# Scores and weighing in two blocks of 128 small matmuls a batch, with the output projection in one block between the score blocks

## The chip, the cores and the metric

The kernel runs on one core of one Trainium2 chip. The metric is the device time of one execution, in microseconds. TensorE (PE) does the matmuls, VectorE (DVE) and ScalarE (ACT) read its results from PSUM, GpSimd (POOL) works on SBUF alone and issues the indirect DMAs, SyncE (SP) issues the other DMAs. Each engine runs its own list of instructions in order and waits on semaphores for the others.

## What is computed

A block of a Flamingo-like model on 8 batches of 256 tokens of width 256: cross attention in which each token attends over its own 16 heads (the scores of a token are a 16 x 16 matrix), then a mixture of 8 experts, two of them for each token.

```python
q = (query @ Wq.T + bq).reshape(b, s, 16, 64)      # k, v likewise, from the context
scores = jnp.einsum('bshd,bsgd->bshg', q, k) * inv_sqrt_dk
attn = jax.nn.softmax(scores, axis=-1)
out = jnp.einsum('bshg,bsgd->bshd', attn, v)
out = jnp.transpose(out, (0, 2, 1, 3)).reshape(b, -1, 16 * 64)
return out @ Wo.T + bo
...
x = x + jnp.tanh(g_xattn[0]) * attention(layernorm(x), ctx_1024)
x = x + jnp.tanh(g_ffn[0]) * experts(layernorm(x))   # top 2 of 8: silu(x @ w_gate.T) * (x @ w_up.T) @ w_down.T
```

## The kernel before

Two phases follow one another. In the first, a batch at a time is attended over, while the projections of the next batch and the routing of the batch before are worked into the same instruction lists; the rows of each token are scattered to regions by expert in DRAM. In the second, 39 tiles of 128 rows go through their experts. The change is in the first phase alone.

Each engine has a function `body(b, left)`, its list for one batch. Batches 0, 1, 6 and 7 are written out, 2 to 5 run in a hardware loop (`batches`, line 305). `first` is batch 0, `last` is batch 7. `ahead(...)` stands for work on batch b + 1: it does nothing in the last.

TensorE's list for one batch is in lines 729 to 768. Its units:

- `scores(b, n)` (line 620), n = 0 to 3: 64 small matmuls each, 64 rows by 32 columns of the array and 64 columns moved, into the two PSUM banks `ps`, of which 256 of 512 columns are used. VectorE's `masked(b, n)` (line 1096) adds the mask and takes each row's minimum in 8 instructions, ScalarE's `exps` makes the exponentials, VectorE's `inverse` the reciprocal of the sums, POOL's `normal` (line 1469) multiplies, VectorE's `turned` (line 1110) transposes by 32 x 32 blocks.
- `weigh(b, n)` (line 640): 64 small matmuls, 32 rows by 64 columns, of the turned weights with the values `v_g`, into the four banks `po`, of which 128 columns are used. VectorE's `result(b, n)` (line 1163) copies them out in two parts, high and low, for the output projection.
- `project(b + 1, units)` (line 580): units q0 to q3 and k0 to k3 of 12 matmuls of 256 columns, v0 to v3 of 6 matmuls of 512. ScalarE copies out q0, q2, k0, k2, k3; VectorE q1, q3, k1 and v0 to v3 (`copy_out`, lines 862 and 1075).
- `project_out(b - 1, t)` (line 705), t = 0, 1: 24 matmuls of 256 columns each; VectorE's `residual(b - 1, t)` (line 1118) reads them out and adds the input. In the last batch `project_last(n)` (line 717) does the projection of that batch in four parts.
- `turn_tokens(b + 1)` (line 611): 4 transposes; ScalarE's `tokens_out` and VectorE's `tokens_lo` read them out.
- `route_a(b - 1)` (line 666), 4 transposes of the normalised rows that VectorE's `norm_2` and `normed_2` (lines 1134 and 1138) make of the residual; `route_b` (line 680), 8 matmuls for the router's logits; `route_c` (line 694), the ranks within an expert. VectorE's `largest` and `choices` (lines 1182 and 1202) follow the logits, `gates_of` and `places` (lines 1214 and 1227) run two batches later.

All units but scores and weigh share two PSUM banks, `pj`. The list `USES` (line 358) gives the order of their uses: a unit's place in it, even or odd, is its bank, 0 or 1. `free_for` (line 380) makes TensorE wait until every earlier use of that bank has been read out and released. Most are released by the one copy that reads them; `turned` (the result of route_a) is released by ScalarE's route_a copy (line 884), `logits` by VectorE at the start of `largest` (line 1188), `tokens` by `tokens_lo`, `rank` in `places`. The order on TensorE, the banks in `USES` and VectorE's list (lines 1243 to 1296) are written out by hand and have to agree.

SP's list for a batch (line 477) loads the inputs, sends each pair of k chunks to the other half of the partitions as soon as it is copied out (`keys_to_other_half`, line 452; `scores(b + 1, 0)` waits for it), and sends the values through DRAM (`values_out`, `values_in`; `weigh(b + 1, 0)` waits for them).

## Time and profile before

| | us |
|---|---|
| median of 3 runs (lowest to highest) | 565.46 (565.46 to 574.03) |
| the profiled execution, whole | 565.69 |
| the profiled execution, its span | 563.8 |

| engine | busy us | share of the span | instructions |
|---|---|---|---|
| PE | 488.3 | 87% | 6772 |
| PE weight loads | 427.7 | 76% | 6773 |
| DVE | 390.1 | 69% | 1333 |
| ACT | 266.3 | 47% | 816 |
| POOL | 192.2 | 34% | 153 |

The span runs from the first to the last instruction; 1.89 us of the execution lie around it. Busy shares are means over stages with different limits, so they are read by batch. Batches begin where their first score matmul starts: batch 0 at 33.4 us, 1 at 65.6, 2 at 101.65, 3 at 142.25, 4 at 179.06, 5 at 215.91, 6 at 252.11, 7 at 287.95; the first matmul of the experts starts at 354.6. A matmul's end is modelled, so a block is measured from its first start to the start of what follows. A bracket behind a row is the engine's idle time ahead of it, with the instruction that ended the idle time.

### The profile page before, as it was taken

The numbers are of one execution on the slowest core, as the hardware profiler recorded it, in microseconds if no ns is written. First come the engines' busy times: TensorE is split into PE (matmuls) and PEld (weight loads), VectorE is DVE, ScalarE is ACT, GpSimd is POOL, SyncE is SP. The second block draws the span as 40 slices with busy tenths as digits, with TensorE's granted clock in tenths as the row PEclk, the third lists the DMA queues.
The fourth block names the chain that finished last, engine by engine and source line by source line (L and its number), as shares of the span: only waits on it lengthen the run. The fifth ranks groups of instructions, "written<-read, shape, count | busy, mean of one in ns | idle before, by whom it ended". The sixth has DMA issues, their size and how long they took to land.

```text
span 563.8 us, 18991 instructions
## 1 busy us (share of the span) xinstructions
PE 488.3 (87%) x6772; PEld 427.7 (76%) x6773; DVE 390.1 (69%) x1333; ACT 266.3 (47%) x816; POOL 192.2 (34%) x153
## 2 busy tenths in 40 slices
PE   2978999899999999999994840899999999999991
PEld 1957888788888888888983740688888888888881
DVE  6765668577687786877867787467667666676661
ACT  3755374272562744626546341445544455444440
POOL 4443122352341421524229542033332333322332
PEclk9999999899999999999996675799999999999997
DMA  8656566443424625244455574443323332333321
GB/s 290 201 171 202 152 185 193 143 123 100 163 84 139 186 58 184 93 123 145 150 171 168 196 276 155 142 94 57 52 46 55 56 56 49 51 49 56 56 33 23
DMA packets 38495, 69.47 MB, mean 123 GB/s; under 512 B 4656, under 2 KB 22832, under 8 KB 36912
## 3 DMA queue, kind: packets, MB, share of 16 engines
q1 hardware_dynamic: 31168, 58.95, 33.8%
q0 software_dynamic: 7152, 9.34, 9.9%
q10 hardware_dynamic: 128, 0.53, 0.4%
q8 instruction: 31, 0.51, 0.4%
q14 instruction: 16, 0.13, 0.1%
HBM read 38.62 MB, written 22.86 MB: 109 GB/s over the span
## 4 chain that ended last, share of the span: by engine, by line
PE 74%; DVE 11%; issue 6%; DMA 3%; POOL 2%; ACT 1%; SPq 1%; POOLq 0%; DVEq 0%; ACTq 0%
PE pj L799 19%; PE pj L606 14%; PE po L829 10%; PE pj L597 7%; PE pj L713 6%; PE ps L634 4%; PE po L653 4%; PE ps L821 4%; PE ps L791 2%; DVE soft L1101 1%; DVE q_n L1090 1%; PE pj L690 1%; DVE toks L1143 1%; DVE soft_t L1115 1%; DMA expert_rows<-toks,place 1%
## 5 line engine op out<-in xcount | busy, mean ns | idle before, releaser
L799 PE MATMUL pj<-gu,xg_t 128*128 x468 | 127.5, 410 | 1.1 <-DVE xg_t L1410 1.1
L1550 POOL DMA_INDIRECT out<-y,w_out x39 | 60.7, 1556 | 151.5 <-DVE y L1397 135.0
L879 ACT ACTIVATE soft<-soft,s_min 128x64 f32<-128x64 f32 x256 | 85.1, 335 | 41.9 <-DVE s_min L1101 41.8
L799 PEld LDWEIGHTS pj<-gu,xg_t 128*128 128x128 f32 x468 | 83.4, 192 | 15.3 <-issue 1.5
L1025 ACT ACTIVATE hid_t<-ps 128x512 fp32r<-128x512 f32 x39 | 23.4, 599 | 94.5 <-PE ps L821 94.5
L1405 DVE TENSOR_TENSOR w_down<-w_d,w_down 128x1024 fp32r<-128x1024 f32 x39 | 47.8, 1226 | 29.1 <-ACT w_down L1011 29.1
L1471 POOL TENSOR_TENSOR soft<-soft,s_inv 128x512 f32<-128x512 f32 x32 | 33.9, 1059 | 95.1 <-DVE s_inv L1108 95.0
L829 PEld LDWEIGHTS po<-w_down,hid_t 128*128 128x128 f32 x468 | 61.2, 190 | 4.7 <-DVE hid_t L1415 1.6
L829 PE MATMUL po<-w_down,hid_t 128*128 128x256 f32 x468 | 62.2, 282 | 1.4 <-DVE hid_t L1415 1.4
L1101 DVE CUSTOM_DVE_ANT_0 soft<-ps,cst 128x64 f32<-128x64 f32 x256 | 39.8, 221 | 33.8 <-PE ps L634 33.6
L606 PE MATMUL pj<-xln_t,w_qkv 128*128 128x256 f32 x384 | 51.5, 292 | 4.5 <-DVEq L397 3.0
L606 PEld LDWEIGHTS pj<-xln_t,w_qkv 128*128 128x128 f32 x384 | 48.4, 197 | 7.2 <-DVEq L397 4.5
L606 PE MATMUL pj<-cx_t,w_qkv 128*128 128x256 f32 x384 | 49.3, 284 | 0.7 <-DVE q_n L1090 0.3
L597 PE MATMUL pj<-w_qkv,cx_t 128*128 128x512 f32 x192 | 49.1, 404 | 0.8 <-ACT k_n L871 0.8
L879 ACT ACTIVATION_READ_ACCUMULATOR soft<-soft,s_min 128x1 f32 x256 | 48.1, 188 | 0.0
L606 PEld LDWEIGHTS pj<-cx_t,w_qkv 128*128 128x128 f32 x384 | 46.1, 188 | 2.4 <-DVE q_n L1090 1.8
L713 PE MATMUL pj<-w_o,o_t 128*128 128x256 f32 x336 | 45.3, 293 | 2.9 <-DVE by_turns L1085 2.2
L713 PEld LDWEIGHTS pj<-w_o,o_t 128*128 128x128 f32 x336 | 42.3, 196 | 5.6 <-DVE by_turns L1085 2.4
L634 PE MATMUL ps<-k_n,q_n 64*32 64x64 f32 x2048 | 37.7, 282 | 8.7 <-DVE s_min L1101 5.6
L1011 ACT ACTIVATE w_down<-w_d 128x1024 fp32r x39 | 41.4, 1061 | 6.5 <-issue 5.4
L1415 DVE TENSOR_TENSOR hid_t<-ps,hid_t 128x512 fp32r<-128x512 f32 x39 | 27.0, 692 | 23.9 <-ACT hid_t L1025 23.9
L597 PEld LDWEIGHTS pj<-w_qkv,cx_t 128*128 128x128 f32 x192 | 34.8, 188 | 10.6 <-issue 2.9
(145 smaller groups left out, 776.3 us busy)
## 6 DMA issues: line engine op xcount, KB each, us to landing
k_n<-k_n SPq DMA_DIRECT2D x64, 128.0 KB
values_by_token<-by_turns SPq DMA_DIRECT2D x16, 512.0 KB, 2.6
stage<-in_wgu SPq DMA_DIRECT2D x8, 1024.0 KB, 5.6
xg<-expert_rows SPq DMA_DIRECT2D x39, 129.0 KB, 2.0
w_d<-in_wd SPq DMA_DIRECT2D x8, 512.0 KB, 4.5
toks<-in_x_perm SPq DMA_DIRECT2D x8, 256.0 KB
cx<-in_ctx_t SPq DMA_DIRECT2D x8, 256.0 KB, 4.4
toks<-in_x SPq DMA_DIRECT2D x8, 256.0 KB, 3.2
```

The source lines that it names most:

```text
L597: mm = nc.tensor.matmul(made[:, :], cx_t[:, part, c, t * P:(t + 1) * P], w_qkv[:, wp, 2, c, half * HD // 2:(half + 1) * HD // 2], start=(k ...
L606: mm = nc.tensor.matmul(made[:, h * S:(h + 1) * S], w_qkv[:, wp, which, c, ch * P:(ch + 1) * P], src[:, part, c, :], start=(k == 0), stop= ...
L634: mm = nc.tensor.matmul(ps[a][j * HALF_B:(j + 1) * HALF_B, g * BLOCK:(g + 1) * BLOCK], q_n[half, m:m + 4, :].rearrange("p t c -> p (t c)") ...
L713: mm = nc.tensor.matmul(made[:, 0:D], o_t[:, op, n, t * P:(t + 1) * P], w_o[:, wp, n, :], start=(k == 0), stop=(k == 3 * QUADS - 1))
L799: mm = nc.tensor.matmul(out[:, :], xg_t[:, slot, xpart, c * P:(c + 1) * P], gu[:, bass.ds(col + (wpart * WGU + at + c * F), F)], start=(k ...
L829: mm = nc.tensor.matmul(p_y[:, 0:D], hid_t[:, slot, hpart, c * P:(c + 1) * P], w_down[:, slot, wpart, c * D:(c + 1) * D], start=(k == 0), ...
L879: ins = nc.scalar.activation(soft[:, n, k, :], soft[:, n, k, :], ACT.Exp, bias=s_min[:, n, k:k + 1], scale=-1.0, accum_out=s_sum[:, n, k:k ...
L1011: nc.scalar.activation(w_down[:, slot, HI, :], w_d[:, bass.ds(col, WD)], ACT.Copy).then_inc(down_hi, 1)
L1101: ins = nc.vector.tensor_tensor_reduce(soft[:, n, k, :], ps[a][:, g * BLOCK:(g + 1) * BLOCK], mask, 1.0, FLT_MAX, ALU.add, ALU.min, s_min[ ...
L1405: nc.vector.tensor_tensor(w_down[:, slot, LO, :], w_d[:, bass.ds(col, WD)], w_down[:, slot, HI, :].bitcast(F32), ALU.subtract).then_inc(do ...
L1471: nc.gpsimd.tensor_tensor(soft[:, n, :, :], soft[:, n, :, :], s_inv[:, n, :].unsqueeze(2).broadcast_to([P, 8, BLOCK]), ALU.mult)\
L1550: pool.indirect_dma_start(out_rows, bass.IndirectOffsetOnAxis(ap=w_out[:, out, 1:2].bitcast(I32), axis=0), y[:, out % 2, :], None, compute ...
```

## The change

TensorE runs the scores of a batch in two blocks of two (0 and 1, then 2 and 3), with both halves of the output projection and the token transposes between the blocks, and the weighing in two blocks of two. Scores n and n + 1 take the two halves of the `ps` banks, weigh n and n + 1 two quarters of the `po` banks. VectorE's `masked` and `result` wait for the whole block, and TensorE waits for both of the block before to be read out. To make room, units of `project` and the routing change places: route_a goes from behind q3 to behind q1, route_b comes between k0 and k1, weigh 2 and 3 come behind k2, and in the last batch project_last 0 and 1 both go ahead of weigh 2. `USES` is changed to match, so `turned` and `logits` come to lie in bank 0, q2 and k1 in bank 1, q3 in bank 0. VectorE's list changes up to `norm_2`; from the copy of q1 on it is as before. The lists of ScalarE, POOL and SP are not changed.

```diff
--- before.py
+++ after.py
@@ -355,7 +355,7 @@
 
 
 
-        USES = ("out0", "tokens", "out1", "v0", "q0", "q1", "q2", "q3", "turned", "k0", "k1", "logits", "k2", "k3",
+        USES = ("out0", "tokens", "out1", "v0", "q0", "q1", "turned", "q2", "q3", "k0", "logits", "k1", "k2", "k3",
                 "v1", "v2", "v3", "rank")
         table, used = {}, [0, 0]
 
@@ -624,14 +624,15 @@
                     for i in range(4):
                         used_up(pe, b - 1, f"q{i}")
                     pe.wait_ge(k_moved, 128 * b + 128)
-                at_least(pe, sm_done, STEPS * b + n)
+                at_least(pe, sm_done, STEPS * b + n // 2 * 2)
                 apart(pe, passed)
                 for g in range(4):
                     for j in range(4):
                         for a in range(2):
                             half = slice(a * DK, (a + 1) * DK)
                             m = GROUP * (4 * n + g) + 4 * j
-                            mm = nc.tensor.matmul(ps[a][j * HALF_B:(j + 1) * HALF_B, g * BLOCK:(g + 1) * BLOCK],
+                            at = (n % 2 * 4 + g) * BLOCK
+                            mm = nc.tensor.matmul(ps[a][j * HALF_B:(j + 1) * HALF_B, at:at + BLOCK],
                                                   q_n[half, m:m + 4, :].rearrange("p t c -> p (t c)"),
                                                   k_n[half, :, :, m:m + 4].rearrange("p r c t -> p r t c"),
                                                   start=True, stop=True)
@@ -642,7 +643,7 @@
                 if n == 0:
                     pe.wait_ge(v_in, 16 * b + 16)
                 pe.wait_ge(pt_done, STEPS * b + n + 1)
-                at_least(pe, ot_done, STEPS * b + n)
+                at_least(pe, ot_done, STEPS * b + n // 2 * 2)
                 apart(pe, passed)
                 for pair in range(2):
                     for parity in range(2):
@@ -650,7 +651,8 @@
                             for j in range(4):
                                 g = 2 * pair + par
                                 keys = slice(j * HALF_B, (j + 1) * HALF_B)
-                                mm = nc.tensor.matmul(po[j][par * DK:(par + 1) * DK, pair * BLOCK:(pair + 1) * BLOCK],
+                                at = (n % 2 * 2 + pair) * BLOCK
+                                mm = nc.tensor.matmul(po[j][par * DK:(par + 1) * DK, at:at + BLOCK],
                                                       v_g[keys, 4 * n + g, parity * DK:(parity + 1) * DK],
                                                       keys_first(soft_t[keys, :], n, g, parity),
                                                       start=(parity == 0), stop=(parity == 1))
@@ -737,32 +739,32 @@
                         project(b + 1, units)
 
                 scores(b, 0)
+                scores(b, 1)
                 if not first:
                     project_out(b - 1, 0)
                 if not last:
                     turn_tokens(b + 1)
-                scores(b, 1)
                 if not first:
                     project_out(b - 1, 1)
                 scores(b, 2)
+                scores(b, 3)
                 ahead("v0")
-                scores(b, 3)
                 ahead("q0", "q1")
-                weigh(b, 0)
-                ahead("q2", "q3")
                 if not first:
                     route_a(b - 1)
+                ahead("q2")
+                weigh(b, 0)
                 weigh(b, 1)
-                ahead("k0", "k1")
+                ahead("q3", "k0")
                 if not first:
                     route_b(b - 1)
-                weigh(b, 2)
                 if last:
                     project_last(0)
-                ahead("k2", "k3")
+                    project_last(1)
+                ahead("k1", "k2")
+                weigh(b, 2)
                 weigh(b, 3)
-                if last:
-                    project_last(1)
+                ahead("k3")
                 ahead("v1", "v2", "v3")
                 if not first and not last:
                     route_c(b - 1)
@@ -1094,11 +1096,12 @@
                     op0=ALU.mult, op1=ALU.add), b - 1, name)
 
             def masked(b, n):
-                dve.wait_ge(s_done, STEPS * b + n + 1)
+                dve.wait_ge(s_done, STEPS * b + n // 2 * 2 + 2)
                 apart(dve, passed)
                 for k in range(8):
                     g, a = k // 2, k % 2
-                    ins = nc.vector.tensor_tensor_reduce(soft[:, n, k, :], ps[a][:, g * BLOCK:(g + 1) * BLOCK],
+                    at = (n % 2 * 4 + g) * BLOCK
+                    ins = nc.vector.tensor_tensor_reduce(soft[:, n, k, :], ps[a][:, at:at + BLOCK],
                                                          mask, 1.0, FLT_MAX, ALU.add, ALU.min,
                                                          s_min[:, n, k:k + 1])
                 ins.then_inc(sm_done, 1)
@@ -1165,8 +1168,8 @@
                 def made(part):
                     return o_t[:, part, 2 * n:2 * n + 2, :].rearrange("p q (j s) -> p j q s", j=4)
 
-                came = po_all[:, :, 0:2 * BLOCK].rearrange("p j (q s) -> p j q s", q=2)
-                dve.wait_ge(o_done, STEPS * b + n + 1)
+                came = po_all[:, :, n % 2 * 2 * BLOCK:(n % 2 + 1) * 2 * BLOCK].rearrange("p j (q s) -> p j q s", q=2)
+                dve.wait_ge(o_done, STEPS * b + n // 2 * 2 + 2)
                 if n == 0:
                     at_least(dve, proj_done, TT * b)
                 nc.vector.tensor_copy(made(HI), came).then_inc(ot_hi, 1)
@@ -1249,22 +1252,22 @@
                         copy_out(b + 1, name)
 
                 masked(b, 0)
+                masked(b, 1)
                 if not isinstance(b, int) or b >= 2:
                     gates_of(b - 2)
                     places(b - 2)
                 if not first:
                     residual(b - 1, 0)
-                masked(b, 1)
+                inverse(b, 0)
                 if not last:
                     tokens_lo(b + 1)
-                inverse(b, 0)
+                if not first:
+                    residual(b - 1, 1)
                 masked(b, 2)
+                masked(b, 3)
                 ahead("v0")
                 turned(b, 0)
-                if not first:
-                    residual(b - 1, 1)
                 inverse(b, 1)
-                masked(b, 3)
                 if not first:
                     norm_2(b - 1)
                 ahead("q1")
```

## Rows read from the trace of the kernel before

**Rows 1.** The page's chain that ended last: shares by engine.

```profile
PE 74%; DVE 11%; issue 6%; DMA 3%; POOL 2%; ACT 1%; SPq 1%; POOLq 0%; DVEq 0%; ACTq 0%
```

**Rows 2.** Busy times by stretch: length; PE, PEld, DVE, ACT, POOL busy; PEclk, DMA, GB/s.

```profile
179.06:215.91 36.85, 34.92 (x701) 30.96 (x702) 27.70 (x133) 18.26 (x79) 12.19 (x13) 1.00 0.43 128
...
287.95:354.00 66.05, 33.09 (x644) 29.55 (x644) 48.55 (x196) 27.41 (x85) 34.59 (x25) 0.67 0.58 196
```

**Rows 3.** TensorE's timeline in one loop batch: start, duration, line, operation, [idle before].

```profile
179.06 1.12 PE L634 MATMUL ps<-k_n,q_n 64*32 64x64 f32 x64 [0.64 <-DVE by_turns L1085]
...
180.11 3.14 PE L713 MATMUL pj<-w_o,o_t 128*128 128x256 f32 x24
...
183.36 0.63 PE L616 MATMUL pj<-cst,toks 128*128 128x128 f32 x4
...
189.24 1.67 PE L597 MATMUL pj<-w_qkv,cx_t 128*128 128x512 f32 x6
...
192.82 3.09 PE L606 MATMUL pj<-xln_t,w_qkv 128*128 128x256 f32 x24 [0.54 <-DVEq L397]
...
195.84 0.91 PE L653 MATMUL po<-soft_t,by_turns 32*64 32x64 f32 x64
...
204.42 0.95 PE L690 MATMUL pj<-w_r,toks 128*128 128x8 f32 x8
...
209.58 0.90 PE L653 MATMUL po<-soft_t,by_turns 32*64 32x64 f32 x64 [0.35 <-issue]
```

**Rows 4.** Weight loads of a score block and the projection behind it, same batch.

```profile
183.91 0.88 PEld L634 LDWEIGHTS ps<-k_n,q_n 64*32 64x32 f32 x64 [0.17 <-issue]
...
184.97 2.94 PEld L713 LDWEIGHTS pj<-w_o,o_t 128*128 128x128 f32 x24 [0.18 <-issue]
```

**Rows 5.** VectorE's timeline in the same batch.

```profile
180.43 0.23 DVE L1101 CUSTOM_DVE_ANT_0 soft<-ps,cst 128x64 f32<-128x64 f32 x1 [1.63 <-PE ps L634]
...
181.59 0.19 DVE L1218 SCALAR_TENSOR_TENSOR keep<-keep,gap 128x32 f32<-128x32 f32 x1
...
184.19 0.48 DVE L1124 SCALAR_TENSOR_TENSOR toks<-pj,g_tanh,toks 128x256 f32<-128x256 f32 x1
...
191.03 0.69 DVE L1085 TENSOR_TENSOR by_turns<-pj,b_v 128x512 f32<-128x512 f32 x1 [0.17 <-PE pj L597]
...
194.27 0.75 DVE L1054 BATCH_NORM_STATS2 st<-toks 128x6 f32<-128x256 f32 x2
...
196.05 1.12 DVE L1090 SCALAR_TENSOR_TENSOR q_n<-pj,b_qk 128x512 f32<-128x512 f32 x1 [0.43 <-PE pj L606]
...
199.03 0.68 DVE L1172 CAST o_t<-po 128x512 fp32r<-128x512 f32 x1
...
204.62 0.69 DVE L1090 SCALAR_TENSOR_TENSOR k_n<-pj,b_qk 128x512 f32<-128x512 f32 x1 [1.30 <-PE pj L606]
...
206.24 0.24 DVE L1191 MAX8 top<-lg 128x8 f32<-128x8 f32 x2 [0.26 <-DVE lg L1186]
```

**Rows 6.** ScalarE's timeline in the same batch.

```profile
198.40 1.31 ACT L871 ACTIVATE q_n<-pj,b_qk 128x256 f32<-128x256 f32 x2
...
200.46 0.60 ACT L886 ACTIVATE toks<-pj 128x512 f32<-128x512 f32 x1 [0.75 <-PE pj L676]
...
203.20 0.84 ACT L871 ACTIVATE k_n<-pj,b_qk 128x256 f32<-128x256 f32 x2 [2.15 <-PE pj L606]
```

**Rows 7.** TensorE's timeline in batches 0, 2 and 7.

```profile
49.00 0.35 PE L653 MATMUL po<-soft_t,by_turns 32*64 32x64 f32 x10 [2.06 <-issue]
...
104.93 4.47 PE L713 MATMUL pj<-w_o,o_t 128*128 128x256 f32 x24 [2.16 <-DVE by_turns L1085]
...
315.02 2.93 PE L724 MATMUL pj<-w_o,o_t 128*128 128x256 f32 x12
```

**Rows 8.** Busy times by stretch, columns as in rows 2, behind two of those waits.

```profile
49.00:52.00 3.00, 3.00 (x33) 2.93 (x33) 1.39 (x2) 1.01 (x2) 0.03 (x1) 1.00 0.75 206
...
107.00:109.00 2.00, 2.00 (x12) 2.00 (x10) 1.40 (x10) 1.82 (x12) 0.00 (x0) 0.50 0.07 25
```

## Prediction

> **What bounds the kernel now.** I read the page's chain first, then the busy times by batch, then one batch's timeline for TensorE, its weight loads, VectorE and ScalarE, and last the stretches in which TensorE stood still. The chain that ends last is 74% matmuls [rows 1]: the reader is to see that little but TensorE's own instruction order sets the end. The batches say the same: a batch of the loop lasts 36.85 us and TensorE is busy for 34.92 of them at a granted clock of 1.00, while VectorE is busy for 27.70 [rows 2]. The last batch with what follows it is another matter (66.05 us, 33.09 of them busy, clock 0.67). So until batch 7 a microsecond that TensorE waits is a microsecond of the total, and VectorE, with 9 us of air per batch, matters only where TensorE waits for one particular result of it.
>
> The batch of rows 3 begins at 179.06; times after T count from there. TensorE's waits in it are small: 0.54 us ahead of q0, 0.35 ahead of weigh 3, about 0.1 ahead of weigh 1, together 1.0 us [rows 3]. The order of before is so built that each result of VectorE which TensorE needs was asked for two or three units earlier. That is what I check for the new order.
>
> **What it removes: switches between small and full matmuls.** Four block boundaries a batch go. A score block takes 1.05 us from its start to that of the next matmul, a weigh block lasts 0.91 [rows 3]. What a boundary costs shows in the weight loads: they stand still for 0.17 us going into a score block and 0.18 coming out, while the 64 loads take 0.88 [rows 4]. So merging two score blocks saves between 0 (where matmuls cover the gaps) and 0.35 us; I take the gap on one side, 0.18, for each of the four, 0.7 us a batch. The Trainium skill says the same of the direction: "TensorEngine Tiling (Array Packing)", Key Properties, states that a change of tiling mode drains the engine. The sum by that rule has the same sign; how large it would have to be is worked out as a rival. The 1.0 us of waits above goes too: q0 and weigh 3 then wait for results that are ready earlier.
>
> **What it adds, step by step in a loop batch.**
> *Out 1.* Both halves of the output projection use bank 0, so out 1 waits until VectorE's residual 0 has read out 0. VectorE now runs masked 0 and masked 1, after the second score block, then gates and places, then residual 0. Masked takes 1.16 us (180.43 to 181.59) and starts 0.3 after its block; gates and places take 2.60 (to 184.19), the residual 0.48 [rows 5]. So residual 0 ends at 1.9 (two blocks) + 0.3 + 1.16 + 0.1 + 1.16 + 2.60 + 0.48 = T+7.7, out 1 starts at 7.8. TensorE is ready at 1.9 + 3.14 (out 0) + 0.1 + 0.63 (tokens) = T+5.8 [rows 3]. Wait: 2.0 us. Before, the second score block stood there and covered it.
> *q1.* Scores 2 and 3 end at 12.8, v0 at 14.5. VectorE does masked 2 and 3 (13.1 to 15.5) before it copies v0 in 0.69 [rows 5], whose bank q1 needs (to 16.2); q0 ends at 16.05. Wait: 0.25.
> *route_a.* It now stands right behind q1, and needs VectorE's normed_2. VectorE's list is unchanged there: turned 0, inverse 1, norm_2 (1.35 us: from 194.27 to where the 0.43 us ahead of 196.05 begin; here 17.0 to 18.4), copy q1, turned 1, inverse 2, normed_2. From the start of the q1 copy to the end of normed_2 is 196.05 to 199.03, 2.98 us [rows 5]. TensorE is through with q1 at 17.85, route_a starts at 18.4 + 2.98 + 0.1 = 21.5. Wait: 3.65. Before, weigh 0, q2 and q3 (4 us) lay in between. Behind route_a in TensorE's queue stands everything else of the batch.
> *q3.* Its bank 0 is now freed by ScalarE's route_a copy, which stands behind the copy of q2: 1.31 and 0.60 us [rows 6]. q2 ends at 23.7, ScalarE frees the bank at 25.9, TensorE has weighed twice by 25.4. Wait: 0.6.
> *k1.* Its bank 1 comes from k0, copied by ScalarE in 0.84 us [rows 6] plus 0.3 of handover; route_b covers some 0.9 [rows 3]. Wait: 0.3.
> *k2.* Its bank 0 is now that of the logits, which VectorE frees in largest, behind copy k1 and turned 3. From the k1 copy to the step after the freeing copy is 204.62 to 206.24, 1.62 us [rows 5], and k1's copy can't start before k1 ends, with k2 next on TensorE. Wait: 1.75 with the handover. Before, k2 waited for k1's copy alone, behind route_b and weigh 2.
> *v3.* Results 2 and 3 both wait for weigh 3, with norm_1 between, so the copy of v1 that frees v3's bank comes late: 0.4, an estimate from the result's two passes of 0.68 [rows 5] and the v unit's 1.67 [rows 3].
> Sum: 2.0 + 0.25 + 3.65 + 0.6 + 0.3 + 1.75 + 0.4 = 8.95; less 1.0 and 0.7: **+7.25 us for a loop batch**.
>
> **The other queues.** SP's copies of k to the other half leave after k3 is copied; after k3 TensorE now has v1, v2, v3 and rank (4.8 us) instead of these and a weigh block (5.7). The trace has no landing time for them; they are hidden if they land within some 3.9 us of the copy. Below: nothing. Above: the 0.8 us lost in front, in six batches, 5 us; I take nothing, as TensorE started the next scores without such a wait with 0.9 more. POOL's normal 1 starts some 3 us later, with the scatter ahead of it as before; turned 1 still has it by then. The values for weigh 0 get later need by 8 us. Nothing there.
>
> **Summing the batches.** Batch 0 has no projection, route or logits: its masked and bank waits trade places, 0 (2 either way). Batch 1 has no gates, so no wait at out 1: 7.25 - 2.0 = 5.25. Batches 2 to 5: 29.0. Batch 6 has no norm_1: 6.85. Batch 7: the out 1 wait (2.0); project_last 1, whose 12 matmuls take 2.93 us at that stage's clock [rows 7], now goes ahead of weigh 2 and 3; and result 2 waits for one more weigh block, 0.9: 5.8 (2.0 if the rest is covered, 8 if the slow clock stretches it). Together **46.9 us**.
>
> **The clock.** After TensorE had stood for 2.16 us, the projection of batch 2 took 4.47 us for its 24 matmuls where 3.14 is usual [rows 3, 7], and the granted clock was 0.50 at 107 to 109, the lower level, 1.2 GHz [rows 8]. After another stop of 2.06 us it stayed at 1.00 [rows 7, 8]. So a fall costs 1.33 us, and the wait at route_a, longer than either, comes six times; I take a fall for each, 8.0 us. Bounds: none, or another six at out 1, 16 us. The Trainium skill speaks against the change here: "TensorE: Matmul & The Clock Gate", Why this matters for your kernels, warns that idle gaps between bursts of matmuls put the clock back to half rate. By that rule I get a rival below.
>
> Sum against the profiled execution's own 565.69 us (span 563.8; median of the runs 565.46, so the same): 565.7 + 46.9 + 8.0 = **621 us**.
>
> **Rivals.**
> 1. The clock holds through the waits, as at 49 us: 613 us. Chance 0.17.
> 2. The clock falls at out 1 as well: 565.7 + 46.9 + 12 x 1.33 = 629 us. The two waits are 10 us apart, each followed by dense work. Chance 0.15. This is where the skill's warning on idle gaps would lead.
> 3. Only the two waits that program order forces remain (route_a behind q1, 3.05; k2 behind k1, 1.75), as VectorE gets through its list sooner than I add up: six times 4.8 - 1.7, plus 2 in batch 7, 587 us. VectorE's air of 9 us speaks for it, the fixed order of its list against. Chance 0.12.
> 4. Other side: the drain at a switch is the real cost of a small block, so that a merged pair costs what one block did. Place: the two score and two weigh pairs. Price: 2 x 1.05 + 2 x 0.91 = 3.9 us a batch, 31 in all, the most that can be had. It decides only where the waits come to less than 4.9 us a batch (3.9 and the 1.0 that goes), a little over half of my 8.95; at 4.8 the six batches come out even, batches 0 and 7 save 7.8 less the 2.0 of out 1, and the time is 559 us, 1% faster. It is the drain rule of the skill page named above, taken to its end. Against it: the 64 loads alone fill 0.88 of the 1.05. Chance 0.05.
>
> **How the numbers follow.** Forecast 0.51. Its bounds: without the clock's fall, with 0.35 a boundary (5.6 less) and 2.0 in batch 7, 603; with two falls, no gain at the boundaries, k's copies exposed and 2 more in batch 7, 641. The range 600 to 641 holds the forecast and rivals 1 and 2, and leaves out rivals 3 and 4, 0.17. Two per cent, 11 us, is about what a measurement of this kernel can tell from no change: faster 0.02, within 0.03, slower 0.95.
>
> **What would show it.** In the changed kernel's timeline TensorE idles 2 us before the second projection block (released by the residual), 3 to 4 before the route_a transposes (released by normed_2), 1.7 between k1 and k2 (released by the logits copy); the granted clock per batch is under 1.00; a loop batch lasts 44 to 46 us; a 128-block of scores takes 1.9 us. The prediction is wrong if a loop batch stays under 40 us, and wrong in its reasons if it lengthens with TensorE busy throughout.

## The result, and the profile after

The changed kernel takes 614.32 us (median of 10 runs, 611.31 to 622.38), the kernel before on the same chips 567.21 (10 runs): a ratio of 1.083, with a 95% interval of 1.079 to 1.087. The forecast was 621 us, in a range of 600 to 641. By medians the change costs 47.1 us where 55.3 were forecast.

The profiled execution of the changed kernel lasted 625.01 us, 10.7 above its median: 2.3 us of these are a wait of TensorE ahead of batch 0, where two instructions of VectorE took 4.92 us (before: 2.80), and 4.4 lie in the expert phase behind batch 7, neither of which the change touches, so I read it batch by batch; that leaves 4.0 us, by which the sums of the eight stretches may be above those of a median execution. First the stretches from one batch's first scores to the next (the last one to the first expert matmul): start and end, length, busy times with counts of PE, PEld, DVE, ACT and POOL, then PEclk, DMA share, GB/s.

```profile
35.86:68.68 32.82, 27.15 (x637) 23.72 (x636) 20.82 (x95) 16.55 (x76) 7.41 (x7) 0.95 0.61 175
68.68:110.48 41.80, 36.34 (x701) 32.84 (x701) 25.07 (x118) 19.98 (x82) 10.67 (x9) 0.92 0.48 158
110.48:157.03 46.55, 36.49 (x700) 32.45 (x701) 29.57 (x136) 18.11 (x80) 14.43 (x14) 0.96 0.35 105
157.03:203.02 45.99, 38.48 (x701) 34.65 (x702) 27.43 (x134) 17.73 (x80) 12.13 (x12) 0.89 0.34 102
203.02:245.62 42.60, 34.85 (x700) 31.00 (x701) 27.46 (x134) 17.74 (x80) 12.13 (x12) 1.00 0.37 111
245.62:291.40 45.78, 38.47 (x701) 34.63 (x701) 27.27 (x134) 17.51 (x80) 12.13 (x12) 0.89 0.34 101
291.40:335.75 44.35, 36.35 (x702) 32.85 (x701) 25.59 (x127) 17.95 (x80) 11.36 (x11) 0.92 0.41 123
335.75:409.58 73.83, 33.67 (x645) 30.06 (x645) 48.74 (x198) 27.45 (x86) 34.61 (x25) 0.68 0.53 179
```

Batch 4 answers to the loop batch of [rows 2]: 42.60 us against 36.85, both at a granted clock of 1.00, and TensorE is busy for the same time, 34.85 against 34.92. So it got nothing more to do; it stands still 5.8 us longer. The two batches around it last over 3 us more than it, at a clock of 0.89. Over the eight stretches the change costs 373.72 - 321.23 = 52.5 us (before: 33.40 to 354.63); the working behind the forecast had 54.9.

Where TensorE stands still shows in its timeline in batch 4, which answers to [rows 3] (start, duration, line, operation, [idle before and what ended it]):

```profile
203.02 2.02 PE L635 MATMUL ps<-k_n,q_n 64*32 64x64 f32 x128 [0.22 <-issue]
204.96 3.13 PE L715 MATMUL pj<-w_o,o_t 128*128 128x256 f32 x24
209.25 0.66 PE L616 MATMUL pj<-cst,toks 128*128 128x128 f32 x4 [1.16 <-DVEq L397]
210.71 3.14 PE L715 MATMUL pj<-w_o,o_t 128*128 128x256 f32 x24 [0.81 <-DVE toks L1127]
213.78 2.39 PE L635 MATMUL ps<-k_n,q_n 64*32 64x64 f32 x128
216.10 1.67 PE L597 MATMUL pj<-w_qkv,cx_t 128*128 128x512 f32 x6
...
219.46 1.67 PE L606 MATMUL pj<-xln_t,w_qkv 128*128 128x256 f32 x12 [0.29 <-DVE by_turns L1087]
224.42 0.66 PE L678 MATMUL pj<-cst,toks 128*128 128x128 f32 x4 [3.29 <-DVE toks L1146]
224.84 1.65 PE L606 MATMUL pj<-xln_t,w_qkv 128*128 128x256 f32 x12
...
228.25 1.68 PE L606 MATMUL pj<-xln_t,w_qkv 128*128 128x256 f32 x12 [0.24 <-ACTq L397]
...
235.46 1.68 PE L606 MATMUL pj<-cx_t,w_qkv 128*128 128x256 f32 x12 [1.52 <-DVEq L397]
...
243.44 1.67 PE L597 MATMUL pj<-w_qkv,cx_t 128*128 128x512 f32 x6 [0.28 <-DVE by_turns L1087]
```

From top to bottom: tokens, out 1, q1, route_a, q3, k2, v3, together 7.59 us. Each is a unit that stands too close behind the result it needs. What VectorE does ahead of the four large waits stands in its timeline in the same batch, which answers to [rows 5]:

```profile
208.97 0.17 DVE L1235 TENSOR_TENSOR rank<-pj,cst 128x16 f32<-128x16 f32 x1
...
210.17 0.48 DVE L1127 SCALAR_TENSOR_TENSOR toks<-pj,g_tanh,toks 128x256 f32<-128x256 f32 x1
...
221.35 1.08 DVE L1092 SCALAR_TENSOR_TENSOR q_n<-pj,b_qk 128x512 f32<-128x512 f32 x1
...
222.96 1.41 DVE L1146 TENSOR_SCALAR toks<-toks,mv,rs 128x256 f32<-128x256 f32 x2
...
233.98 0.69 DVE L1092 SCALAR_TENSOR_TENSOR k_n<-pj,b_qk 128x512 f32<-128x512 f32 x1 [0.92 <-PE pj L606]
...
235.21 0.14 DVE L1189 COPY lg<-pj 128x16 f32<-128x16 f32 x1
```

The read of `rank` at 208.97 gives bank 1 to the tokens, the residual at 210.17 gives bank 0 to out 1, the normed tokens from 222.96 on are route_a's, and the copy of the logits at 235.21 frees k2's bank: each of the four units starts on TensorE within 0.2 us of the end of what it waited for.

Last the clock. In batch 3 the same wait of 3.29 us ends like this on TensorE, and out 1 ahead of it too is slow, as it is in batch 7 (the last line):

```profile
164.72 4.63 PE L715 MATMUL pj<-w_o,o_t 128*128 128x256 f32 x24 [0.80 <-DVE toks L1127]
...
179.91 1.11 PE L678 MATMUL pj<-cst,toks 128*128 128x128 f32 x4 [3.29 <-DVE toks L1146]
180.68 2.91 PE L606 MATMUL pj<-xln_t,w_qkv 128*128 128x256 f32 x12
...
344.50 4.46 PE L715 MATMUL pj<-w_o,o_t 128*128 128x256 f32 x24 [2.33 <-DVE toks L1127]
```

Two short stretches behind the waits at route_a, in batches 3 and 4 (columns as above), show why the work there is slow in the one and not in the other: the granted clock is at its lower level, 1.2 GHz, in the first.

```profile
180.00:183.00 3.00, 3.00 (x15) 3.00 (x16) 0.00 (x0) 0.00 (x0) 0.00 (x0) 0.50 0.00 0
224.40:227.40 3.00, 2.98 (x109) 2.85 (x113) 0.00 (x0) 0.88 (x2) 0.00 (x0) 1.00 0.00 0
```

The clock fell behind route_a in five of the six batches, for (1.11 - 0.66) + (2.91 - 1.65) = 1.7 us each (1.6 to 1.9 with the weigh block behind), and at out 1 in batches 3, 5 and 7, for 1.3 to 1.5 each: eight falls, some 13 us. The trace of the kernel before has a fall of its own, of 1.3 us, at the projection that opens batch 2 (4.47 us [rows 7]), where the changed kernel has none (3.14). So the clock accounts for some 11.7 of the 52.5 us.

### The profile page after: what moved, and what is told of

Same layout as the page of the kernel before. It is cut to its first block, busy times and chain, and to the rows that moved or that the text cites. A ratio compares the mean times of both kernels' runs of the same rounds, so it can differ in the third digit from the quotient of the medians.

```text
span 623.2 us, 18987 instructions
## 1 busy us (share of the span) xinstructions
PE 500.8 (80%) x6772; PEld 440.7 (71%) x6773; DVE 390.0 (63%) x1333; ACT 263.0 (42%) x816; POOL 211.9 (34%) x153
## 4 chain that ended last, share of the span: by engine, by line
PE 32%; DMA 29%; DVE 19%; issue 12%; POOL 3%; ACT 2%; SPq 1%; POOLq 1%; DVEq 0%; ACTq 0%
DMA out<-y,w_out 26%; PE pj L606 11%; PE ps L635 4%; PE pj L715 4%; PE po L655 4%; DVE soft L1104 4%; PE pj L597 3%; DVE soft_t L1118 2%; DVE o_t L1175 1%; DMA expert_rows<-toks,place 1%; DVE toks L1146 1%; DVE by_turns L1087 1%; PE pj L801 1%; PE pj L678 1%; DVE st L1056 1%
## 5 line engine op out<-in xcount | busy, mean ns | idle before, releaser
L1553 POOL DMA_INDIRECT out<-y,w_out x39 | 80.6, 2066 | 136.3 <-DMA out<-y,w_out 114.4
L606 PE MATMUL pj<-xln_t,w_qkv 128*128 128x256 f32 x384 | 60.5, 316 | 5.2 <-DVE by_turns L1087 2.0
L606 PEld LDWEIGHTS pj<-xln_t,w_qkv 128*128 128x128 f32 x384 | 56.1, 220 | 8.2 <-DVE by_turns L1087 3.2
L606 PE MATMUL pj<-cx_t,w_qkv 128*128 128x256 f32 x384 | 51.8, 285 | 10.1 <-DVEq L397 9.1
L1104 DVE CUSTOM_DVE_ANT_0 soft<-ps,cst 128x64 f32<-128x64 f32 x256 | 38.5, 220 | 28.2 <-PE ps L635 28.1
L606 PEld LDWEIGHTS pj<-cx_t,w_qkv 128*128 128x128 f32 x384 | 46.9, 188 | 12.3 <-DVEq L397 10.3
L715 PE MATMUL pj<-w_o,o_t 128*128 128x256 f32 x336 | 48.2, 305 | 8.8 <-DVE toks L1127 6.1
L597 PE MATMUL pj<-w_qkv,cx_t 128*128 128x512 f32 x192 | 50.8, 408 | 5.3 <-DVE by_turns L1087 4.0
L715 PEld LDWEIGHTS pj<-w_o,o_t 128*128 128x128 f32 x336 | 45.3, 209 | 11.8 <-DVE toks L1127 7.9
L1175 DVE CAST o_t<-po 128x512 fp32r<-128x512 f32 x32 | 21.6, 675 | 49.6 <-PE po L655 49.6
L873 ACT ACTIVATE k_n<-pj,b_qk 128x256 f32<-128x256 f32 x48 | 20.1, 471 | 72.4 <-PE pj L606 72.4
```

What stands on the lines that cost most here:

```text
L597: mm = nc.tensor.matmul(made[:, :], cx_t[:, part, c, t * P:(t + 1) * P], w_qkv[:, wp, 2, c, half * HD // 2:(half + 1) * HD // 2], start=(k ...
L606: mm = nc.tensor.matmul(made[:, h * S:(h + 1) * S], w_qkv[:, wp, which, c, ch * P:(ch + 1) * P], src[:, part, c, :], start=(k == 0), stop= ...
L715: mm = nc.tensor.matmul(made[:, 0:D], o_t[:, op, n, t * P:(t + 1) * P], w_o[:, wp, n, :], start=(k == 0), stop=(k == 3 * QUADS - 1))
L1104: ins = nc.vector.tensor_tensor_reduce(soft[:, n, k, :], ps[a][:, at:at + BLOCK], mask, 1.0, FLT_MAX, ALU.add, ALU.min, s_min[:, n, k:k + 1])
L1175: nc.vector.tensor_copy(made(HI), came).then_inc(ot_hi, 1)
L1553: pool.indirect_dma_start(out_rows, bass.IndirectOffsetOnAxis(ap=w_out[:, out, 1:2].bitcast(I32), axis=0), y[:, out % 2, :], None, compute ...
```

## The experiments

A handoff is the moment at which one engine must have read out a bank, or made an input, before TensorE's next unit can start. The theory: in the new order TensorE comes too early to three of them (route_a behind normed_2; k2 and the logits on one bank; masked 1 ahead of gates, places and the residual), and the waits let TensorE's clock fall. The rival at first: the merged blocks themselves cost. Unless the text says otherwise, an edit is made to the changed kernel. Each ratio is against the kernel before on the same chip, whose medians were 565.3 to 566.6 us. The us that come back are counted from 614.32, which was measured on chips where the kernel before took 567.21; by the ratios up to 3 us less come back.

**The route_a transposes back behind q3.**

```diff
-        USES = (..., "q1", "turned", "q2", "q3", "k0", ...
+        USES = (..., "q1", "q2", "q3", "turned", "k0", ...
...
-                if not first:
-                    route_a(b - 1)
                 ahead("q2")
                 weigh(b, 0)
                 weigh(b, 1)
-                ahead("q3", "k0")
+                ahead("q3")
+                if not first:
+                    route_a(b - 1)
+                ahead("k0")
```

> The changed kernel with one unit put back: route_a stands behind q3 again (banks to match), everything else as changed. Theory of handoffs: the 3.3 us wait ahead of route_a goes in batches 1 to 6 (20 us), and with it most of the falls of the clock behind it (about 1.4 us in five of six batches, 7 us): 585 to 592 us against 614. Rival, the merged blocks themselves cost the time: 610 us or more, with the wait only moved to another place.

592.7 us, a ratio of 1.048 (1.044 to 1.052): 21.6 us come back. TensorE's timeline in one batch:

```profile
252.23 1.67 PE L606 MATMUL pj<-xln_t,w_qkv 128*128 128x256 f32 x12 [0.49 <-ACT q_n L874]
...
256.86 0.60 PE L678 MATMUL pj<-cst,toks 128*128 128x128 f32 x4
258.20 1.68 PE L606 MATMUL pj<-cx_t,w_qkv 128*128 128x256 f32 x12 [0.74 <-DVE q_n L1093]
```

The wait ahead of route_a is gone and with it the fall of the clock behind it. In its place q2 waits 0.49 for ScalarE and k0 0.74 for VectorE, two small handoffs that I hadn't reckoned with. They are more than the 0.7 us by which the time lies above the expected range, and they come back below.

**The logits back behind k1.**

```diff
-        USES = (..., "k0", "logits", "k1", "k2", ...
+        USES = (..., "k0", "k1", "logits", "k2", ...
...
-                ahead("q3", "k0")
+                ahead("q3", "k0", "k1")
...
-                ahead("k1", "k2")
+                ahead("k2")
```

> The changed kernel with route_b behind k1 again, so that k2 no longer takes the bank of the logits. Theory of handoffs: the 1.52 us wait ahead of k2 goes in batches 1 to 6: 603 to 607 us, clock as before. Rival, k2 then waits for the copy of k1 as long: no change, 614.

606.41 us, 1.074 (1.068 to 1.081): 7.9 us come back, inside what was expected. The interval touches that of the changed kernel (1.079 to 1.087), so the total alone would not settle it; the trace does. The wait at k2 is gone, and batch 4, which has no fall of the clock in either kernel, takes 41.06 us instead of 42.60.

**Gates and places back ahead of masked 0 and masked 1.**

```diff
-                masked(b, 0)
-                masked(b, 1)
                 if not isinstance(b, int) or b >= 2:
                     gates_of(b - 2)
                     places(b - 2)
+                masked(b, 0)
+                masked(b, 1)
```

> The changed kernel with gates and places ahead of masked 0 on VectorE, where it otherwise waits for the score block. Theory of handoffs: the waits ahead of the token transposes (1.15) and of the second projection block (0.81), 2.3 in batch 7, fall to 0.3 or less together, 11 us in all, and the falls of the clock at the projection go too (3 us): 598 to 604 us. Rival, the time of VectorE is only moved, since masked 0 starts later and everything behind it too: 611 or more.

608.41 us, 1.077 (1.073 to 1.081): 5.9 us come back, less than expected. This interval touches the changed kernel's too. The wait ahead of the tokens (5.3 us over five batches) went, but the six waits ahead of out 1, 6.1 us together, were still 5.2: in batches 2 and 7 they fell (0.81 to 0.24 and 2.33 to 0.72), in batches 3 to 5 they rose from 0.8 to about 1.0, in batch 6 from 0.58 to 1.20. In that trace the clock falls at out 1 in no batch. The reason for the waits shows in the next kernel.

**All three together.** The diffs of the three kernels above in one.

> The changed kernel with all three undone at once: blocks of 128 and the projection in one block, but route_a behind q3, route_b behind k1, gates and places ahead of masked 0. Theory of handoffs: what remains is the gain of the blocks, about 0.3 us a batch, and the 1.0 us a batch of small waits that the old order had: 555 to 563 us, under the kernel before. Rival, merged blocks start VectorE's chain later and so cost time by themselves: 570 us or more.

574.2 us, 1.017 (1.012 to 1.022). Of the 47 us, 40.1 are back by the medians (the three alone add up to 35.4), some 37 by the ratios, but the merged blocks do not win anything. TensorE's timeline in batch 5 names the small waits that remain:

```profile
226.16 3.13 PE L715 MATMUL pj<-w_o,o_t 128*128 128x256 f32 x24 [1.06 <-DVE toks L1128]
...
234.95 1.67 PE L606 MATMUL pj<-xln_t,w_qkv 128*128 128x256 f32 x12 [0.39 <-DVE by_turns L1088]
237.11 1.68 PE L606 MATMUL pj<-xln_t,w_qkv 128*128 128x256 f32 x12 [0.49 <-ACT q_n L874]
...
243.08 3.08 PE L606 MATMUL pj<-cx_t,w_qkv 128*128 128x256 f32 x24 [0.73 <-DVE q_n L1093]
```

The wait of 1.06 us has a cause of its own. VectorE's second instruction of the gates, then POOL's only one in that stretch:

```profile
219.90 1.22 DVE L1224 TENSOR_TENSOR keep<-keep,hot 128x16 f32<-128x16 f32 x1
...
219.79 1.30 POOL L1465 TENSOR_TENSOR cx_t<-cx,cx_t 128x512 fp32r<-128x512 f32 x1 [3.60 <-ACT cx_t L912]
```

In the changed kernel the same VectorE instruction took 0.17 us, 3.3 us after POOL's had ended. Here it begins inside POOL's 1.30 us and ends with it: putting the gates first ran them into POOL. So it is in batches 3 to 6 here and in the kernel with the gates alone put back (1.22 to 1.29 us); in batches 2 and 7 of that kernel, where the two don't meet, the instruction took 0.17 us and the wait at out 1 fell. "SBUF — State Buffer", Who interferes with whom, in the Trainium skill has it that a VectorE instruction with two SBUF inputs contends with a GpSimd instruction that reads SBUF; by that rule the trace agrees.

**Nothing changed but TensorE kept busy ahead of route_a.** 22 matmuls whose results nobody reads fill the wait in batches 1 to 6.

```diff
+            def hold(b):
+                pe.wait_ge(ot_done, STEPS * b)
+                apart(pe, passed)
+                for k in range(22):
+                    nc.tensor.matmul(po[0][:, 0:D], cx_t[:, HI, 0, 0:P], w_qkv[:, HI, 2, 0, 0:D], start=True, stop=True)
...
                 ahead("q0", "q1")
+                if not first and not last:
+                    hold(b)
```

> The changed kernel with 22 additional matmuls of 256 columns ahead of route_a in batches 1 to 6; their result is never read, so they only keep TensorE at work through the wait for normed_2 and leave all waits as they are. Theory that the idle time there lowers the clock: the slow stretch behind route_a (route_a, q2 and weigh at the lower clock, 1.85 us a batch) goes in most of the six batches: 602 to 608 us against 614. Rival, the clock falls for another reason (the projection waits, the small matmuls): 612 us or more.

606.42 us, 1.068 (1.061 to 1.075): 7.9 us less for added work. TensorE's timeline in batch 5:

```profile
245.50 4.63 PE L721 MATMUL pj<-w_o,o_t 128*128 128x256 f32 x24 [0.81 <-DVE toks L1135]
...
257.25 2.76 PE L686 MATMUL po<-w_qkv,cx_t 128*128 128x256 f32 x22
260.82 0.66 PE L678 MATMUL pj<-cst,toks 128*128 128x128 f32 x4 [0.81 <-DVE toks L1154]
```

route_a still comes when VectorE is ready, but takes 0.66 us now in all six batches (in batch 2 a short fall comes later, in the weigh block: 1.94 us for 1.59); at out 1, where nothing was added, three falls remain, now in batches 4, 5 and 6. Batch 3, with no fall, takes 42.80 us, as batch 4 of the changed kernel did (42.60): the waits are what they were. So the clock's price at route_a is shown by itself: 7.9 us, or 1.6 for each of the five falls that the one trace of the changed kernel has.

**The kernel before with its gates and places ahead of masked 0.**

```diff
-                masked(b, 0)
                 if not isinstance(b, int) or b >= 2:
                     gates_of(b - 2)
                     places(b - 2)
+                masked(b, 0)
```

> The kernel before, with gates and places ahead of masked 0 on VectorE and nothing else. If that helps by itself, the gain of the third undoing is not a handoff of the changed kernel: under 562 us. If it only undoes what the merged blocks did: 563 to 567 us, no change.

565.4 us, 0.999 (0.995 to 1.003): that piece of order alone is worth nothing in the old blocks, where a score block stands between the halves of the projection. The gates meet POOL's instruction here too (1.20 to 1.27 us in batches 3 to 6), so what it would be worth without that is not shown.

**Merged blocks among the old units.** The kernel with all three put back, and further towards the old order: q0 to q3 in a row again with route_a behind them, project_last 1 behind weigh 3, and on VectorE residual 0 ahead of masked 1 and the copy of q3 ahead of result 0. The diff is against the kernel with all three put back.

```diff
-                ahead("q0", "q1")
-                ahead("q2")
-                weigh(b, 0)
-                weigh(b, 1)
-                ahead("q3")
+                ahead("q0", "q1", "q2", "q3")
                 if not first:
                     route_a(b - 1)
+                weigh(b, 0)
+                weigh(b, 1)
                 ahead("k0", "k1")
...
                 if last:
                     project_last(0)
-                    project_last(1)
                 ahead("k2")
                 weigh(b, 2)
                 weigh(b, 3)
+                if last:
+                    project_last(1)
...
                 masked(b, 0)
-                masked(b, 1)
                 if not first:
                     residual(b - 1, 0)
+                masked(b, 1)
...
-                result(b, 0)
                 ahead("q3")
+                result(b, 0)
```

> The kernel with all three undone, and the handoffs that were still tight there loosened: q3 and route_a ahead of weigh 0 and 1, q3 copied ahead of result 0, residual 0 ahead of masked 1, project_last 1 behind weigh 3. All blocks are still pairs. Theory: what kept it at 574 us are the waits ahead of the second projection block (1.05) and of k0 (0.73) and batch 7 (3 us); with them gone 559 to 566 us. Rival, pairs of blocks cost time whatever the order: 572 us or more.

573.9 us, 1.010 (1.002 to 1.019): no gain here either. TensorE's timeline in batch 4, then the stretch of batch 7 and what TensorE does at its start:

```profile
200.33 0.66 PE L678 MATMUL pj<-cst,toks 128*128 128x128 f32 x4 [0.54 <-ACT q_n L873]
...
206.71 1.68 PE L606 MATMUL pj<-cx_t,w_qkv 128*128 128x256 f32 x12 [0.37 <-DVE k_n L1092]
```

```profile
292.13:364.07 71.94, 33.12 (x646) 29.48 (x645) 50.70 (x198) 27.70 (x86) 34.59 (x25) 0.68 0.53 182
```

```profile
292.13 1.99 PE L635 MATMUL ps<-k_n,q_n 64*32 64x64 f32 x124
295.93 0.39 PE L635 MATMUL ps<-k_n,q_n 64*32 64x64 f32 x4 [1.81 <-issue]
296.25 4.63 PE L715 MATMUL pj<-w_o,o_t 128*128 128x256 f32 x24
```

Batch 4 lasts 37.05 us against 36.85 before: its waits are 2.6 us, where before had 1.7 with the one at the batch's end, and that is more than the saved boundaries give. So in the loop the pairs about come out even (batches 3 to 5 are 0.2 to 0.5 us longer). The loss lies behind it: batch 6 is 2.7 us longer, with a wait of 2.06 us ahead of route_a, and batch 7 is 5.3 us longer than before (66.68). Of these 5.3, 3.3 are a gap of 1.81 us inside the first score pair, in which TensorE waited for nothing that the profile shows, and the slow out 0 behind it (4.63 us for 3.14). The kernel with all three put back has the same gap; the kernel before has none in its first score blocks of that batch. Why it comes, no run shows.

**The same, with the first score pair split again** around the first half of the projection.

```diff
-                at_least(pe, sm_done, STEPS * b + n // 2 * 2)
+                at_least(pe, sm_done, STEPS * b + min(n, 2))
...
                 scores(b, 0)
-                scores(b, 1)
                 if not first:
                     project_out(b - 1, 0)
                 if not last:
                     turn_tokens(b + 1)
+                scores(b, 1)
...
-                dve.wait_ge(s_done, STEPS * b + n // 2 * 2 + 2)
+                dve.wait_ge(s_done, STEPS * b + (1, 2, 4, 4)[n])
```

> As the run with the old units and all pairs, but scores 0 and 1 are two blocks again, with the first projection block between them; the other three pairs stay. Theory: the first pair is the one that holds up VectorE, as masked 0 has to wait for scores 1, and its merging saves only 0.15 us: 556 to 563 us, below the run with all pairs by 2 us or more. Rival, every merged pair is worth the same: 1 us slower than that run.

575.0 us, 1.014 (1.007 to 1.022): the same as the kernel above. The first pair alone is not what cost there; batch 7 still takes 70.67 us, now with a gap of 1.36 us inside its second score pair.

**Merged weigh blocks alone**, in the kernel before, and not in the last batch. The places in `po` and the waits of weigh and result, left out here, change as in the changed kernel.

```diff
-                weigh(b, 0)
+                if last:
+                    weigh(b, 0)
                 ahead("q2", "q3")
                 if not first:
                     route_a(b - 1)
+                if not last:
+                    weigh(b, 0)
                 weigh(b, 1)
...
+                ahead("k2")
                 weigh(b, 2)
                 if last:
                     project_last(0)
-                ahead("k2", "k3")
                 weigh(b, 3)
+                ahead("k3")
...
-                result(b, 0)
                 ahead("q3")
+                result(b, 0)
```

> The kernel before with the weigh blocks alone merged in pairs, in batches 0 to 6 (0 and 1 behind route_a, 2 and 3 behind k2), and q3 copied ahead of result 0; scores, projection, banks and the last batch as before. Theory: what kept the kernels with all undone slower are the paired scores (copies of v0 and q0 come late, and the last batch loses 3 to 5 us), not the paired weigh blocks, which take away the waits ahead of weigh 1 and weigh 3 (0.12 and 0.35 us) and 0.2 of switching a batch: 559 to 564 us, 0.5 to 1% below the kernel before. Rival, paired weigh blocks cost as much as paired scores, by the results that come together: 566 us or more.

570.21 us, 1.007 (1.004 to 1.010), a little slower. TensorE's timeline in batch 5:

```profile
238.53 0.66 PE L677 MATMUL pj<-cst,toks 128*128 128x128 f32 x4 [0.54 <-ACT q_n L876]
...
244.89 1.67 PE L606 MATMUL pj<-cx_t,w_qkv 128*128 128x256 f32 x12 [0.36 <-DVE k_n L1095]
```

Two boundaries went and two waits came, in just the places where the single weigh blocks had stood: ahead of route_a for ScalarE's copy of a q unit, ahead of k2 for VectorE's copy of k1. Batches 3 to 6 are 0.1 to 0.5 us longer than before, and so is the last batch by 0.8, in which TensorE's order is the old one. In the profiled execution another 2.2 us lie in batch 2, whose opening projection took 5.49 us behind a wait of 3.49, where before had 4.47 behind 2.16 [rows 7]; whether the pairs cause that wasn't tried.

No version beat the kernel before.

## Why the forecast came out, and which steps missed

*The mechanism held.* The loss is idle time of TensorE at handoffs that the order forces, with VectorE's list as the late party, and the clock on top. Moving three handoffs back brings 37 to 40 of the 47 us; filling one wait with matmuls that nobody reads brings 7.9 by the clock alone. Rival 4, that a merged pair costs what one block did, fell: with the waits down to 2.6 to 3.1 us a batch the kernel should have been faster by it, and isn't, and a score pair takes 1.94 us to the next matmul in batch 4 where one block took 1.05.

*Terms of the loop batch* (forecast, then batch 4): out 1 2.0 / 1.97; q1 0.25 / 0.29; route_a 3.65 / 3.29; q3 0.6 / 0.24; k1 0.3 / none; k2 1.75 / 1.52; v3 0.4 / 0.28. The sum is 7.6, not 8.95: route_a, q3 and k1 were each taken 0.3 to 0.4 too high, k2 and v3 a little, and q1 a little too low. With what fell away taken off, the batch grew by 5.75 us where 7.25 were forecast.

*A place missed.* I put the whole 2.0 at out 1. In the trace 1.16 of it stand one unit earlier, ahead of the token transposes. Their bank 1 was last used by `rank`, which `places` reads, and `places` too had moved behind masked 1. I had followed the bank of out 1 only. The sum is the same because one late list sets both.

*The gain at the boundaries.* I took 0.7 us a batch. Before, batch 4 less its waits (0.54, 0.12, 0.35 and 0.68) is 35.16 us; the changed kernel's, less 7.59 and 0.17 at its end, is 34.84: 0.3. In the two kernels with the order put back, the same reckoning gives some 0.7. Taken from the blocks themselves, without the waits behind them, it is 0.56 in batch 4: the two score pairs take 1.94 and 2.32 us to the next matmul where their single blocks took 2.10 and 2.48 together, the two weigh pairs 1.60 and 1.62 where these took 1.79 and 1.67. The size was about right; what failed, in the expectation for the kernel with all three put back, is the thought that it is a net gain. The 1.0 us of waits that "goes too" went, but its like came back elsewhere: with every handoff moved back, 2.6 to 3.1 us of waits remained. A single small block between two full units gives VectorE or ScalarE the time to empty a bank; a pair of them gives that time twice in one place and not at all in the other.

*The clock: the term that was mis-sized.* I took six falls at route_a at 1.33 us, 8.0. There were five there and three at out 1, at 1.3 to 1.7 each, some 13. So the truth lay between the forecast and rival 2: a fall is not certain behind 3.3 us (batch 4 kept 1.00), nor behind the waits at tokens and out 1, some 2 us together (a fall in three of the six batches that have them). That idle gaps put the clock back, as "TensorE: Matmul & The Clock Gate", Why this matters for your kernels, of the Trainium skill warns, the trace agrees with in eight of these twelve places.

*The sum.* In the profiled execution: 52.5 measured, 54.9 forecast. With the falls of both traces taken out (some 11.7) it is 40.8 against 46.9: waits over by 6, clock under by 3.7. Two misses of opposite sign made the total look better than its terms, and that part of the closeness is luck. Against the median, the forecast is 6.7 us high.

*Batch 7.* Forecast +5.8, as 2.0 ahead of out 1, 2.93 for project_last 1 and 0.9 for result 2. Measured +7.15, and the timeline says where. TensorE first:

```profile
360.44 1.11 PE L678 MATMUL pj<-cst,toks 128*128 128x128 f32 x4 [9.18 <-DVE toks L1146]
...
372.12 1.94 PE L655 MATMUL po<-soft_t,by_turns 32*64 32x64 f32 x128
375.65 3.13 PE L726 MATMUL pj<-w_o,o_t 128*128 128x256 f32 x24 [1.59 <-DVE o_t L1177]
...
386.19 1.12 PE L678 MATMUL ps<-cst,last_rows 128*128 128x128 f32 x4 [7.06 <-DVE last_rows L1146]
```

Then VectorE's results 2 and 3:

```profile
374.18 0.69 DVE L1175 CAST o_t<-po 128x512 fp32r<-128x512 f32 x1 [1.19 <-PE po L655]
...
375.51 0.68 DVE L1175 CAST o_t<-po 128x512 fp32r<-128x512 f32 x1
```

route_a starts 24.7 us into the batch (before: 21.2), +3.5. In that are 1.55 us more of wait ahead of out 1 (2.33, before 0.78), out 1's slow clock (4.46 for 3.13) and a gap of 0.99 us inside the first score pair in which nothing was awaited that the profile shows; not all of the three reaches route_a, which waits for VectorE. From there to the end of the last weigh block it is 13.6 us (before: 11.6), +2.0: the 12 matmuls of project_last 1 went ahead, but a gap of 1.87 us that TensorE had there before is gone. From there to the last transposes 12.13 instead of 10.76, +1.4: both results wait for the pair, so result 3 starts 1.33 behind result 2, which before had run ahead of the last block. All three terms are there, and all three were mis-sized: out 1's wait is 1.55, not 2.0, project_last's part 2.0, not 2.93, the results' 1.4, not 0.9. What the forecast put at nothing in that batch are the gap and the slow clock, 2.3 us together. Which part the paired scores have when everything else is put back is left open, since the gap comes there too.

## What to carry to other kernels

In a kernel that its own in-order queue bounds, a small block between two large ones is also cover: before merging blocks, write down for each unit which bank it takes, who empties that bank and what runs meanwhile, for every bank, not only the one that the edit names. Price a wait with what the clock does behind it, as a chance and not as a certainty. And test the promised gain (here, fewer switches) with the order put right, since a large loss from the order can hide that there was little to win.

## What the runs showed that I had not expected

Adding 22 useless matmuls in each of six batches made the changed kernel 7.9 us faster: keeping TensorE at its higher clock was worth 1.6 us a batch where the fall came.

A VectorE instruction on 128x16 elements took 1.22 us instead of 0.17 while POOL ran a 1.30 us instruction. In batches 3 to 6 it cancelled what the reordering of the gates was to bring at out 1, though not at the tokens. This is read from the timelines, of batches in which the two meet and of batches in which they don't; a kernel with POOL's instruction moved away wasn't run.

In batch 7, TensorE stood still inside a score pair without a wait that the profile shows, for 0.99 us in the changed kernel and 1.81 among the old units. There, that gap and the slow clock behind it are 3.3 of the some 8 us by which the kernel stays behind the kernel before, so how much the pairs themselves cost is not settled.
